# One visit of TensorE for the routing sums of two phases, with a fourth token-major buffer, and a later place for the slot queries and keys

**Profiler page.** How to read it: one execution, slowest core, us unless ns; L and a number is a source line. 1 busy time by engine, 2 the same in 40 slices (tenths; PEclk the granted TensorE clock), 3 DMA queues, 4 the chain that set the end, 5 groups by cost and what they waited for, 6 DMA issues and landing times.

```text
span 1094.0 us, 15603 instructions; the slowest of 8 cores (1091.4 to 1094.0 us)
## 1 busy us (share of the span) xinstructions
PE 1062.7 (97%) x5402; PEld 485.5 (44%) x5509; DVE 641.7 (59%) x1123; ACT 458.7 (42%) x693; POOL 21.8 (2%) x42
## 2 busy tenths in 40 slices
PE   3999999999999999999999999999999999999998
PEld 1444444444444444444444444444444444444443
DVE  3776756677666666664766676747567333323323
ACT  4256474674684584555475563634244000000000
POOL 1010000000000000000000000010000000000000
PEclk9999999999999999999999999999999999999999
DMA  8992318414618537528050508186993999999998
GB/s 178 198 219 53 116 37 195 117 56 99 155 37 194 116 78 154 155 37 195 1 149 6 154 1 193 19 154 108 133 162 120 312 330 321 329 322 325 330 318 295
DMA packets 98684, 176.96 MB, mean 162 GB/s; under 512 B 62366, under 2 KB 66992, under 8 KB 92848
## 3 DMA queue, kind: packets, MB, share of 16 engines
q1 hardware_dynamic: 81024, 111.78, 37.4%
q0 software_dynamic: 8224, 30.63, 18.3%
q10 hardware_dynamic: 9360, 33.56, 7.6%
HBM read 143.66 MB, written 48.23 MB: 175 GB/s over the span
## 4 chain that ended last, share of the span: by engine, by line
PE 80%; DMA 10%; SPq 7%; issue 1%; DVE 1%; DVEq 0%; ACT 0%; POOLq 0%; ACTq 0%
PE ps L353 56%; PE ps L330 10%; PE ps L575 9%; DMA sb_wp<-wp_pk 4%; DMA sb_ys<-ys_out 4%; SPq L139 4%; SPq L145 3%; PE ps L291 1%; DMA out<-sb_xo 1%; DMA sb_x_sl<-x 1%; PE ps L340 1%; PE ps L593 1%; PE ps L372 1%; PE ps L406 0%; PE ps L299 0%
## 5 line engine op out<-in xcount | busy, mean ns | idle before, releaser
L353 PE MATMUL ps<-sb_xn_f,sb_wp 128*128 128x512 bf16 x2996 | 674.6, 380 | 7.1 <-DMA sb_wp<-wp_pk 1.9
L353 PEld LDWEIGHTS ps<-sb_xn_f,sb_wp 128*128 128x128 bf16 x3072 | 298.6, 98 | 361.0 <-issue 9.1
L714 DVE SCALAR_TENSOR_TENSOR sb_a_sb<-sb_g_sb,sb_s_sb 128x512 f32<-128x512 f32 x128 | 88.7, 693 | 181.4 <-ACT sb_s_sb L983 176.8
L910 DVE TENSOR_TENSOR sb_xo<-ps,sb_xo 128x1024 f32<-128x1024 f32 x63 | 75.2, 1221 | 162.2 <-PE ps L593 90.1
L980 ACT ACTIVATE sb_g_sb<-ps,sb_cols 128x512 f32<-128x512 f32 x128 | 87.7, 685 | 183.4 <-PE ps L353 182.9
L724 DVE TENSOR_TENSOR_SCAN sb_ys<-sb_a_sb,sb_ys,sb_b_sb 128x512 bf16<-128x512 f32 x120 | 154.0, 1284 | 9.0
L983 ACT ACTIVATE sb_s_sb<-ps,sb_cols 128x512 f32<-128x512 f32 x128 | 87.5, 684 | 108.4 <-PE ps L353 106.6
L575 PE MATMUL ps<-sb_Wo,sb_yo 128*128 128x512 bf16 x564 | 125.1, 379 | 0.7 <-issue 0.2
L19 ACT ACT_TABLE_LOAD x95 | 121.9, 1283 | 2.7 <-PEq L1103 1.1
L330 PE MATMUL ps<-sb_xn_f,sb_w1t 128*128 128x512 bf16 x505 | 120.1, 379 | 0.4
L640 DVE BATCH_NORM_STATS2 sb_cols<-sb_x_sl 128x6 f32<-128x512 f32 x128 | 81.1, 675 | 45.4 <-DMA sb_x_sl<-x 45.4
(11 more groups left out here) (152 smaller groups left out, 286.6 us busy)
## 6 DMA issues: line engine op xcount, KB each, us to landing
sb_x_sl<-x SPq DMA_DIRECT2D x32, 1024.0 KB, 9.8
sb_xo<-x SPq DMA_DIRECT2D x32, 1024.0 KB, 36.2
out<-sb_xo ACTq DMA_DIRECT2D x63, 512.0 KB, 13.0
ys_out<-sb_ys SPq DMA_DIRECT2D x14, 1024.0 KB, 11.9
sb_yo<-ys_out SPq DMA_DIRECT2D x9, 1024.0 KB, 40.9
sb_wp<-wp_pk POOLq DMA_DIRECT2D x8, 768.0 KB, 11.1
sb_cw<-Whh_pk POOLq DMA_DIRECT2D x6, 1024.0 KB, 17.0
sb_ys<-ys_out SPq DMA_DIRECT2D x5, 1024.0 KB, 41.3
```

Source lines behind the costliest of these rows:

```text
L353: mm = pe.matmul(W[w_bank(g)], t.wp[:, j].rearrange("p (c k m) -> p c k m", c=3, k=ND)[:, c, k], t.xn_f[:, ph % 3, k, :], start=(k == 0), ...
L714: ve.scalar_tensor_tensor(t.a_sb, t.g_sb[:, j % 2, :], -2.0, t.s2_sb[:, j % 2, :], ALU.mult, ALU.mult)
L910: ve.tensor_add(t.xo[n % NXB][:, i, :], t.pair[i], t.xo[n % NXB][:, i, :]).then_inc(sem["ve_add"], 1)
```

**Timings so far.**

| what | value |
|---|---|
| time, median of 3 runs | 1102.55 us (1101.25 to 1104.66) |
| time of the profiled execution | 1095.57 us |
| its span, slowest core | 1094.0 us (all cores 1091.4 to 1094.0) |
| granted TensorE clock, by core | 0.999 to 1.0 |
| PE busy | 1062.7 us, 97% of the span |
| PEld (weight load) busy | 485.5 us, 44% |
| DVE busy | 641.7 us, 59% |
| ACT busy | 458.7 us, 42% |
| chain that ended last | PE 80%, DMA 10%, queue of SyncE 7% |

**Reference program.**

```python
xn = _layernorm(x)                                    # x: 8 x 8192 x 1024
# first branch, over 8192 tokens
w, k = xn @ Wp + bp                                   # first two thirds of the columns
u = xn @ Wu + bu
s = sig(w) * (s * tanh(k) + u) + (1 - sig(w)) * s     # scan over tokens; ys are all s
first = ys @ Wo + bo
# second branch: 64 slots
h = gelu(concat(xn, slot_mean) @ w1 + b1)             # 512 wide
logits = (h @ w2 + b2) / (abs(tau) + 0.1)
alpha = softmax over the top 8 of 64 logits           # tokens x 64
slot_input = alpha.T @ xn                             # 64 x 1024, a sum over all tokens
si = slot_input / alpha.sum(tokens)
gi = si @ Wih.T + bih;  gh = S @ Whh.T + bhh
S_new = gated update of S from gi and gh
q, k, v = S_new @ wq + bq, S_new @ wk + bk, S_new @ wv + bv
y = layernorm(S_new + softmax(q @ k.T * scale) @ v)
second = alpha @ (y @ wvp + bvp) @ wo + bo
out = x + first + second
```

**Change tried.**

`slots` is called for odd phases alone and works on two phases: first the sums of p-1 and p, then the four transposes of alpha, into two halves of the used part of X[1]. al_bf has two buffers, xn_tm four. ScalarE copies both transposed alphas at that place. The waits of the hidden layer, of `alpha`, of `normalize` and of the weight loads into xn_tm are adapted. `st_qk` (queries and keys) moves from after the last gate group of phase 14 to after the first of phase 15. To make room in SBUF, rz shares the place of h_f, and s0_h that of svw.

```diff
     def slots(p):
         pe.wait_ge(sem["ve_alpha"], p + 1)
-        for i in range(TPT):
-            for f in range(2):
-                mm = pe.matmul(S[f * 64:(f + 1) * 64, :], t.al_bf[:, i, :],
-                               t.xn_tm[:, p % 3, i, f * 512:(f + 1) * 512],
-                               start=(p == 0 and i == 0), stop=(p == NPH - 1 and i == TPT - 1))
-        mm.then_inc(sem["pe_slot"], 1)
+        for r in (p - 1, p):
+            for i in range(TPT):
+                for f in range(2):
+                    mm = pe.matmul(S[f * 64:(f + 1) * 64, :], t.al_bf[:, r % 2, i, :],
+                                   t.xn_tm[:, r % 4, i, f * 512:(f + 1) * 512],
+                                   start=(r == 0 and i == 0), stop=(r == NPH - 1 and i == TPT - 1))
+            mm.then_inc(sem["pe_slot"], 1)
         pe.wait_ge(sem["se_hf"], p * 4 + 3)
...
-        for a in range(2):
-            mm = pe.transpose(Xb[1][:, a * 128:(a + 1) * 128],
-                              t.al_bf[:, 2 * a:2 * a + 2, :].rearrange("p a s -> p (a s)"),
-                              t.ident)
-        mm.then_inc(sem["pe_aT"], 1)
+        for r in (p - 1, p):
+            for a in range(2):
+                mm = pe.transpose(Xb[1][:, (2 * (r % 2) + a) * 128:(2 * (r % 2) + a + 1) * 128],
+                                  t.al_bf[:, r % 2, 2 * a:2 * a + 2, :].rearrange("p a s -> p (a s)"),
+                                  t.ident)
+            mm.then_inc(sem["pe_aT"], 1)
...
         elif jh == 2:
...
+            elif p >= 2:
+                pe.wait_ge(sem["se_aT"], p // 2 * 2)
             else:
-                pe.wait_ge(sem["se_aT"], p)
+                pe.wait_ge(sem["se_hf"], 3)
...
-                if c == 2 and J - 6 in ROUTE:
+                if c == 2 and J - 6 in ROUTE and ROUTE.index(J - 6) % 2 == 1:
                     slots(ROUTE.index(J - 6))
...
-                    elif g == 23:
+                if ph == NPH - 1:
+                    if g == 0:
                         st_qk()
...
     def alpha(p):
         ve.wait_ge(sem["se_exps"], p + 1)
-        if p >= 1:
-            ve.wait_ge(sem["pe_aT"], p)
+        if p >= 2:
+            ve.wait_ge(sem["pe_aT"], p - 1)
...
     def normalize(q, i0, i1):
-        if q >= 3:
-            se.wait_ge(sem["pe_slot"], q - 2)
+        if q >= 4:
+            se.wait_ge(sem["pe_slot"], q - 3)
...
     def alpha_T(p):
-        se.wait_ge(sem["pe_aT"], p + 1)
+        se.wait_ge(sem["pe_aT"], p // 2 * 2 + 2)
...
-            if J - 6 in ROUTE:
+            if J - 6 in ROUTE and ROUTE.index(J - 6) % 2 == 1:
+                alpha_T(ROUTE.index(J - 6) - 1)
                 alpha_T(ROUTE.index(J - 6))
...
-    t.xn_tm = at("xn_tm", [128, 3, TPT, 1024], BF16, r_tm)
+    t.xn_tm = at("xn_tm", [128, 4, TPT, 1024], BF16, r_tm)
```

More of the change, by code:

```diff
@@ L112, in transpose_xn @@
             sy.dma_start_transpose(out=t.xn_f[:, p % 3, :, i * 128:(i + 1) * 128],
-                                   in_=t.xn_tm[:, p % 3, i, :]).then_inc(sem[f"ld_xf{p % 3}"], 16)
+                                   in_=t.xn_tm[:, p % 4, i, :]).then_inc(sem[f"ld_xf{p % 3}"], 16)
     sy.dma_start(out=t.cpack, in_=t.i_cpack).then_inc(sem["ld_const"], 16)
@@ L239, in gpsimd_program @@
     gp.dma_start(out=t.wv[0], in_=wv[:, :, 0]).then_inc(sem["ld_wv"], 16)
-    gp.wait_ge(sem["pe_slot"], NPH)
+    gp.wait_ge(sem["pe_slot"], 13)
     gp.dma_start(out=t.wv[1], in_=wv[:, :, 1]).then_inc(sem["ld_wv"], 16)
@@ L533, in tensor_program @@
                         st_snew_T()
-                    elif g == 23:
+                if ph == NPH - 1:
+                    if g == 0:
                         st_qk()
-                if ph == NPH - 1:
-                    if g == 3:
+                    elif g == 3:
                         st_scores()
@@ L705, in alpha @@
         for i in range(TPT):
-            al = ve.tensor_scalar(t.al_bf[:, i, :], t.e_al[:, i, :], t.alns[:, i:i + 1], None,
+            al = ve.tensor_scalar(t.al_bf[:, p % 2, i, :], t.e_al[:, i, :], t.alns[:, i:i + 1], None,
                                   ALU.mult)
@@ L938, in normalize @@
     def normalize(q, i0, i1):
-        if q >= 3:
-            se.wait_ge(sem["pe_slot"], q - 2)
+        if q >= 4:
+            se.wait_ge(sem["pe_slot"], q - 3)
         se.drain()
         for i in range(i0, i1):
-            se.activation(t.xn_tm[:, q % 3, i, :], t.x_sl[:, i // 2, i % 2, :], AF.Identity,
+            se.activation(t.xn_tm[:, q % 4, i, :], t.x_sl[:, i // 2, i % 2, :], AF.Identity,
                           bias=t.smrn[:, i:i + 1], scale=t.sr[:, i:i + 1]).then_inc(
@@ L968, in alpha_T @@
     def alpha_T(p):
-        se.wait_ge(sem["pe_aT"], p + 1)
-        se.activation(t.alT[:, 2 * p * 128:(2 * p + 2) * 128], Xb[1][:, 0:256], AF.Identity,
+        se.wait_ge(sem["pe_aT"], p // 2 * 2 + 2)
+        se.activation(t.alT[:, 2 * p * 128:(2 * p + 2) * 128],
+                      Xb[1][:, p % 2 * 256:(p % 2 + 1) * 256], AF.Identity,
                       accum_out=t.den_p[:, p:p + 1]).then_inc(sem["se_aT"], 1)
@@ L1158, in build_nc @@
     r_w1t = region(8192)
-    r_tm = region(24576)
+    r_tm = region(32768)
     r_xr = region(16384)
@@ L1195, in build_nc @@
     t.dump = at("dump", [128, 512], BF16, r_al)[:]
-    t.al_bf = new("al_bf", [128, TPT, 64], BF16)[:]
+    t.al_bf = new("al_bf", [128, 2, TPT, 64], BF16)
     t.alT = new("alT", [128, T // 2], BF16)
-    t.svw = new("svw", [128, 1024], BF16)
+    r_sw = region(2048)
+    t.s0_h = at("s0_h", [128, 512], F32, r_sw)[:]
+    t.svw = at("svw", [128, 1024], BF16, r_sw)
     t.gh = new("gh", [128, 3, 512], F32)
-    t.rz = new("rz", [128, 2, 512], F32)
+    t.rz = at("rz", [128, 2, 512], F32, r_hf)
     t.snew = new("snew", [128, 512], F32)[:]
-    t.s0_h = new("s0_h", [128, 512], F32)[:]
     t.s0f = new("s0f", [128, 4, 128], BF16)[:]
```

**Forecast.** TensorE (PE) was taken to bound the kernel: 1102.55 us less 3.1 for eight joint visits and 1.0 for the wait of the queries and keys gives 1098.4 us, a gain of 0.37%, with 1095.8 to 1101.8 as the range.

**Outcome.** About level: a run takes 0.32% less time than it did.

The kernel with the change takes 1098.8 us (median of 13 runs), beside 1102.55 us before (13 runs next to them). The ratio is 0.9968 with a 95% interval of 0.9959 to 0.9976, so the gain by the ratio is 3.5 us, and lies between 2.6 and 4.5 us. The change made the kernel faster by about 0.3%.

The account below looks back on a forecast made before the run.

Parts of the forecast that it names:

- TensorE bounds the kernel here: Wherever the change acts, TensorE is busy for 97% of the span, so its own time and one 1.0 us wait count.
- over 0.3%: Whole kernel: faster by over 0.3%, chance 0.60, against 0.35 for within 0.3% and 0.05 for slower.
- the fixed price of a visit: Sums and transposes on TensorE: about 0.44 us of a 1.42 us visit; eight pairs save 3.5 us, counted as 3.1.
- the wait of the queries: TensorE's 1.0 us wait for snf at queries and keys; one more gate group ahead (1.73 us) covers it.
- the price is paid once for each visit: Entering, passing from sums to transposes and leaving cost the same whatever the work; a double visit takes 2.40 us, not 2.84.
- two sums run side by side: A visit's eight sums take only 0.99 us, as if paired: four slots of 0.216 are 0.86 us.
- the copies on ScalarE are no new wait: After the transposes, two copies take 2 x 0.57 us, while TensorE has 3.5 us of work before needing the bank.
- the strongest way to end slower: ScalarE late to the copies: third hidden part waits, 1 us at each of eight visits, ending at about 1106 us.
- the wait that the fourth buffer relaxes: A wait of ScalarE, relaxed by the fourth buffer, that held nothing up; no gain counted.

**Why the prediction was right, with one term too large and one too small.**

**Right: TensorE bounds the kernel here, so what counts is its own time and its one wait in this part.** The change cut the stretch from the first matmul of the hidden layer to the first of the output stage from 754.61 to 751.60 us, and the time from 1102.55 to 1098.8 us (ratio 0.9968, 0.9959 to 0.9976). The main cause is that eight joint visits save eight entries and exits of TensorE, 0.23 us each: with the joint visits alone the stretch was 752.79 us (1.8 us less; ratio of the time 0.9981, 0.997 to 0.9991). The rest is idle time ahead of the queries that a gate group now fills: with the queries and keys moved alone the stretch was 753.41 us (1.2 us less; ratio 0.9988, 0.9979 to 0.9997). Together 3.0 us, which is the whole gain of the stretch. The gain of the time, 3.5 us by the ratio (2.6 to 4.5), agrees with it; that it was over 0.3%, as was held likelier than not, is not settled by an interval that begins at 0.24%.

**Too large: the fixed price of a visit.** The prediction took a visit of TensorE to the sums and transposes as 1.42 us, from the gate matmul before it to the one behind, with 0.44 us of fixed price, and counted 3.1 us for eight pairs. A visit costs 1.20 us and its fixed price is 0.23; a joint visit takes 2.17 us, so eight pairs save 8 x (2 x 1.20 - 2.17) = 1.8 us. The step that failed is the end of the visit, where the next gate matmul was read 0.34 us after the transposes. That start is late by one matmul, because the record of the first gate matmul is missing on that core. The gate matmuls and their weight loads there (count, then shortest, median and longest duration in ns), and the weight loads for gates that had started by 757.72 us:
```profile
L353 PEld LDWEIGHTS ps<-sb_xn_f,sb_wp x3072: 95/98/181, 21.9 to 846.6; 128*128 128x128 bf16 x192
L353 PE MATMUL ps<-sb_xn_f,sb_wp x2996: 376/379/631, 21.9 to 846.8; 128*128 128x512 bf16 x200
757.65 0.15 PEld L353 LDWEIGHTS ps<-sb_xn_f,sb_wp 128*128 128x128 bf16 x2
```
There are 3072 weight loads and 2996 matmuls, so 76 matmuls are not in the trace. Behind this visit two weight loads had started by 757.72, and the first gate matmul listed starts only at 757.92. The same visit, the last, on core 1 of the same execution, with the weight loads around its start:
```profile
755.82 0.10 PEld L353 LDWEIGHTS ps<-sb_xn_f,sb_wp 128*128 128x128 bf16 x1
756.35 0.57 PEld L291 LDWEIGHTS ps<-sb_xn_tm,sb_al_bf 128*64 128x64 bf16 x8 [0.42 <-issue]
756.35 1.05 PE L291 MATMUL ps<-sb_xn_tm,sb_al_bf 128*64 128x512 bf16 x8
757.33 0.28 PE L299 MATMUL ps<-sb_cols,sb_al_bf 128*128 128x128 bf16 x2
757.46 2.75 PE L353 MATMUL ps<-sb_xn_f,sb_wp 128*128 128x512 bf16 x12
```
Here the gate matmuls start 757.46 - 757.33 = 0.13 us after the transposes. The difference of 0.34 - 0.13 = 0.21 us is one slot of a gate matmul (0.216). On the core that was read 11 of the 16 visits come out at 1.20 us and five at 1.42; on core 1 all 16 cost 1.20. One visit was read where 16 were there.

**Too small: the wait of the queries.** The prediction took the wait of the queries and keys as the 1.0 us that the list of waits gives. Idle time in that list begins at the end of the last matmul's pipeline, but the slot of the next one begins earlier. By starts the gap was 1.20 us (the gate matmuls' last slot ended at 798.49, the queries began at 799.68), and 1.20 us is what the move gave. The two errors, 1.3 us too much and 0.2 too little, are smaller than the half width of the range. With both terms as measured the sum is 1102.55 - 1.8 - 1.2 = 1099.5 us, which is inside the interval too; that the predicted 1098.4 lies nearer to the measured 1098.8 is luck.

**Right: the price is paid once for each visit, whatever its work.** With the sums of each visit cut into four pieces between gate matmuls, and no matmul added, the kernel took 1111.26 us, 9.4 us more by the ratio (1.0085), and the stretch 765.50: 10.9 us for 48 more entries and exits, 0.227 us each, the same 0.23 that a joint visit saves. The prediction also read that two sums run side by side: the 16 sums of a joint visit take 1.85 us from their start to that of the transposes (753.08 to 754.93), where 16 slots of 0.216 in a row would be 3.5.

By the Trainium skill ("TensorEngine Tiling (Array Packing)", "Tiling Modes", "Key Properties"), a change of the tiling mode drains TensorE, while a change of tile within one mode does not. The trace agrees in this: the price shows where 128x128 matmuls meet the sums' 128x64, about 0.09 us in (the sums start 0.31 us after the last gate matmul, whose slot is 0.22) and 0.12 out (757.33 - 756.35 = 0.98 us for four slots of 0.216), and none shows between the transposes and the gates, both 128x128, nor between the gates and the hidden layer, both 128x128 too, whose eight matmuls take 731.86 - 730.13 = 1.73 us, eight slots. By the single records of core 1, alike in all 16 visits, the price is 0.093 us ahead of the first sum, 0.024 between the first pair of sums and the second, 0.099 behind the last pair, and 0.011 behind the first matmul that follows: 0.227 us. The weight load of the last gate matmul starts at 755.82, one slot ahead of that matmul (756.04), but the first load of the sums starts only with the first sum, at 756.35, 0.09 us after the last gate's slot ended. So the load of the new shape is not hidden behind the matmul before it. No run here separates a drain from this exposed load; that stays open.

**Right: the copies on ScalarE are no new wait.** Both copies of the transposed alphas take 0.84 us after the transposes, less than the 2 x 0.57 counted, and no wait of TensorE for them is listed. So the strongest way to end slower, a wait of the hidden layer behind both copies at each visit, did not come.

**Right: the wait that the fourth buffer relaxes held nothing up.** With the buffers alone and 16 visits the stretch was 754.61 us, as before, and the ratio 1.0001 (0.9992 to 1.0011).

**What to carry to other kernels.**

Where TensorE is the bound, look for matmuls of another stationary shape that are woven into a stream: here they cost a fixed price at each entry and exit besides their slots (0.23 us for the two). Gather them into fewer visits, and pay for that with a buffer. Read such a price from start to start, over all the visits and on more than one core, and compare the counts of matmuls and weight loads first: one missing record makes a matmul's slot look like an overhead. For a change of 0.3%, compare a stretch that is the same on undisturbed cores; single executions differ by more than that in the stages where DMA ends the waits.

**What the runs showed of the hardware beyond what was expected.**

The transposes cost nothing beyond their own slots: four in a joint visit take 0.23 us from their start to that of the next gate matmul, two take 0.12, so 0.06 us each. Nearly all that the exit costs lies with the sums before them.

The output stage differs from core to core by more than the whole gain: from its first matmul to the end of the span one core took 244.0 us and another 248.3 us in the same execution of the kernel after, and the second waited 4.6 us in all for loads from ys_out, the first not at all. In the execution of before that was profiled one core alone waited for such a load, 0.8 us, and took 244.9 us; this is why its span, 1094.0 us, is shorter than the 1095.7 us of the faster kernel.
